# Pairwise-kernel graph layer with residual and layer norm: K transposed through DRAM instead of on TensorE

## The edit

K of pairs 0 to 14 is stored to a DRAM scratch, read back in blocks and turned by VectorE into SBUF; only the last pair's K is still turned by TensorE. The columns of `work` and `adj_off` are ordered by blocks of 32, so that both 128-row tiles lie in one run. The inverse norms are turned by VectorE and stored in 4 rows of 32 values for each tile. `proj_bank` has four banks, `kv_bank` two. VectorE still adds the diagonal to X (the centring). The lists of all engines are ordered anew. The diff, cut to its core:

```diff
         xq = sb("xq", [P, 2, 2 * WIDE])
         work = sb("work", [P, 2, 3, WIDE])
-        kt_hi = sb("kt_hi", [P, 2, NT, N], F32R)
-        kt_lo = sb("kt_lo", [P, 2, NT, N], F32R)
+        kt_hi = sb("kt_hi", [P, 2, NT, NT, P], F32R)
+        kt_lo = sb("kt_lo", [P, 2, NT, NT, P], F32R)
         x_spill = nc.dram_tensor("x_spill", [2, NT, P, WIDE], F32)
-        r_spill = nc.dram_tensor("r_spill", [2, P, NT], F32)
+        k_spill = nc.dram_tensor("k_spill", [2, NT, P, N], F32)
+        r_spill = nc.dram_tensor("r_spill", [2, NT, P], F32)
         y = sb("y", [P, 2, NT, D])
-        adj_off = sb("adj_off", [P, NT, NT, P])
+        adj_off = sb("adj_off", [P, NT, P // BLK, NT, BLK])
         ident = sb("ident", [P, P])
         junk_d = sb("junk_d", [P, 2, NT, P])
...
         floor = sb("floor", [P, 2, 2, NT])
         sums = sb("sums", [P, 2, 2, NT])
...
@@ -150,16 +165,17 @@
 
 
         bank = [ctx.enter_context(nc.psum_tensor(f"bank{i}", [P, WIDE], F32)) for i in range(8)]
-        proj_bank = bank[0:3]
-        kv_bank = bank[3]
+        proj_bank = bank[0:4]
         x_bank = bank[4:6]
-        kt_bank = bank[6:8]
+        kv_bank = bank[6:8]
 
 
         x_loaded = [sem(f"x_loaded{b}") for b in range(2)]
         blk_loaded = [sem(f"blk_loaded{b}") for b in range(2)]
...
         def tail_bank(b, t):
 
-            return (kv_bank, x_bank[0], x_bank[1], proj_bank[0])[2 * b + t]
+            return kv_bank[t] if b == 0 else proj_bank[t]
 
         def pbank(k):
 
-            return proj_bank[(PREP + k) % 3]
+            return proj_bank[(PREP + k) % 4]
 
...
@@ -306,15 +321,34 @@
                     sp.dma_start(xq[j * BLK:(j + 1) * BLK, b].rearrange("c (k f) -> c k f", f=P),
                                  cols).then_inc(xq_loaded[b], 16)
 
+            def spill_k(q, b):
+                if not live(q):
+                    return
+                sp.wait_ge(k_ready, upto(q, 4, 2 * b + 2))
+                sp.dma_start(k_spill[b].rearrange("h p f -> p h f"),
+                             wk(b, KER).rearrange("p (h f) -> p h f", h=NT)).then_inc(k_spilled[b], 16)
+
+            def return_k(q, b):
+                if not live(q):
+                    return
+                sp.wait_ge(k_spilled[b], 16 * (q + 1))
+                run = NT * BLK
+                for j in range(P // BLK):
+                    cols = k_spill[b].rearrange("h (i c) f -> c (h i) f", c=BLK)[:, :, run * j:run * (j + 1)]
+                    sp.dma_start(wk(b, COS)[j * BLK:(j + 1) * BLK].rearrange("c (k f) -> c k f", f=run),
+                                 cols).then_inc(kq_loaded[b], 16)
+
             def store_r(p, b):
-                sp.wait_ge(pool_steps, upto(p, 6, 3 * b + 1))
-                sp.dma_start(r_spill[b], rnorm[:, b]).then_inc(r_stored[b], 16)
+                sp.wait_ge(r_turned, upto(p, 2, b + 1))
+                for t in range(NT):
+                    sp.dma_start(r_spill[b, t].rearrange("(j c) -> j c", c=BLK),
+                                 rnormT[t::BLK, b]).then_inc(r_stored[b], 16)
 
             def spread_r(p, b):
                 if not live(p):
                     return
-                sp.wait_ge(r_stored[b], 16 * (p + 1))
-                sp.dma_start(r_row[:, b], r_spill[b].rearrange("p t -> (p t)").partition_broadcast(P)).then_inc(r_loaded[b], 16)
+                sp.wait_ge(r_stored[b], 32 * (p + 1))
+                sp.dma_start(r_row[:, b], r_spill[b].rearrange("t p -> (t p)").partition_broadcast(P)).then_inc(r_loaded[b], 16)
...
             for b in range(2):
                 load_blocks(0, b)
-            for h in range(NT):
-                sp.dma_start(adj_off[:, h],
-                             adj.rearrange("(t p) (h n) -> h p t n", p=P, n=P)[h]).then_inc(adj_loaded, 16)
+            sp.dma_start(r_row[:], adj.rearrange("(t p) m -> p t m", p=P)).then_inc(adj_loaded, 16)
             sp.dma_start(scal[:, 0:1], gate_logit.partition_broadcast(P)).then_inc(scal_loaded, 16)
...
@@ -341,17 +373,21 @@
 
                 q = p - 1
                 return_x(q, 1)
+                spread_r(q, 1)
+                load_blocks(p + 1, 1)
+                load_x(q, 0)
+                load_x(q, 1)
+                spill_k(q, 0)
                 load_blocks(p + 2, 0)
+                return_k(q, 0)
+                spill_k(q, 1)
                 store(q - 1, 0)
-                load_blocks(p + 1, 1)
-                spread_r(q, 1)
-                load_x(q, 0)
                 store(q - 1, 1)
-                load_x(q, 1)
                 spill_x(p, 0)
                 store_r(p, 0)
+                return_k(q, 1)
+                spread_r(p, 0)
                 return_x(p, 0)
-                spread_r(p, 0)
                 spill_x(p, 1)
                 store_r(p, 1)
...
@@ -405,11 +446,13 @@
                                         by_feature(w_parts[2][0][:, k]).bitcast(F32),
                                         ALU.subtract).then_inc(v_split, 1)
 
-            pool.wait_ge(adj_loaded, 16 * NT)
+            pool.wait_ge(adj_loaded, 16)
             for t in range(NT):
-                nc.gpsimd.affine_select(out=adj_off[:, t], in_=adj_off[:, t], compare_op=ALU.not_equal, fill=0.0,
-                                        base=-t * P, pattern=[[P, NT], [-1, P]],
-                                        channel_multiplier=1).then_inc(adj_ready, 1)
+                nc.gpsimd.affine_select(out=r_row[:, t], in_=r_row[:, t], compare_op=ALU.not_equal, fill=0.0,
+                                        base=t * P, pattern=[[-1, N]], channel_multiplier=1).then_inc(adj_cleared, 1)
+            pool.wait_ge(adj_cleared, NT)
+            nc.gpsimd.tensor_copy(adj_off[:].rearrange("p h j t a -> p (h j) t a"),
+                                  r_row[:].rearrange("p t (k a) -> p k t a", a=BLK)).then_inc(adj_ready, 1)
...
@@ -456,28 +499,19 @@
             def pair(p):
 
                 q = p - 1
-                layer_norm(q - 1, 1)
-                inverse_norms(p, 0)
-                floors(p, 0)
-                mean(q, 0)
-                inverse_norms(p, 1)
-                floors(p, 1)
-                mean(q, 1)
-                layer_norm(q, 0)
+                for b in range(2):
+                    mean(q - 1, b)
+                for b in range(2):
...
@@ -564,21 +598,28 @@
                     return
                 act.wait_ge(coef_steps, upto(q, 6, 3 * b + 3))
                 for t in range(NT):
-                    nc.scalar.activation(wk_h(b, GAUSS)[:, :, t], wk_h(b, GAUSS)[:, :, t], ACT.Copy,
+                    nc.scalar.activation(wk_row(b, GAUSS, t), wk_row(b, GAUSS, t), ACT.Copy,
                                          scale=coef[:, b, G, t:t + 1]).then_inc(gk_ready, 1)
 
             def kt_hi_part(q, b):
                 if not live(q):
                     return
-                act.wait_ge(kt_done, upto(q, 2, b + 1))
                 if live(q - 1):
                     act.wait_ge(out_done, upto(q - 1, 4, 2 * b + 2))
-                nc.scalar.copy(kt_hi[:, b], kt_bank[b][:].rearrange("p (t n) -> p t n", t=NT)).then_inc(kt_hi_ready, 1)
+                if is_last(q):
+                    act.wait_ge(kt_done, b + 1)
+                    nc.scalar.copy(kt_hi[:, b].rearrange("p t h n -> p h t n"),
+                                   x_bank[b][:].rearrange("p (h t n) -> p h t n", h=NT, t=NT)).then_inc(kt_hi_ready, 1)
+                else:
+                    act.wait_ge(kt_turned, upto(q, 2, b + 1))
+                    nc.scalar.copy(in_kt(kt_hi, b), wk(b, GAUSS)).then_inc(kt_hi_ready, 1)
...
@@ -596,35 +637,36 @@
                 q = p - 1
                 proj_hi_part(p, 0)
                 proj_hi_part(p, 1)
+                squares(q - 1, 0)
                 proj_hi_part(p, 2)
-                normalise(q - 1, 0)
                 proj_hi_part(p, 3)
-                gauss(q, 0)
+                proj_hi_part(p, 4)
+                gauss_scaled(q, 0)
                 squares(q - 1, 1)
-                proj_hi_part(p, 4)
                 proj_hi_part(p, 5)
-                gauss_scaled(q, 0)
                 proj_hi_part(p, 6)
                 proj_hi_part(p, 7)
                 gauss(q, 1)
+                normalise(q - 1, 0)
+                gauss_scaled(q, 1)
+                save_x(p, 0, 0)
+                save_x(p, 0, 1)
                 normalise(q - 1, 1)
                 kt_hi_part(q, 0)
-                turn_hi(p + 1, 1 - parity, 0)
-                save_x(p, 0, 0)
-                save_x(p, 0, 1)
-                gauss_scaled(q, 1)
                 save_x(p, 1, 0)
                 save_x(p, 1, 1)
-                kt_hi_part(q, 1)
+                if is_last(p):
+                    return
+                turn_hi(p + 1, 1 - parity, 1)
                 proj_hi_part(p, 8)
                 proj_hi_part(p, 9)
-                if is_last(p):
-                    return
-                squares(q, 0)
-                turn_hi(p + 1, 1 - parity, 1)
```

(280 more changed lines are left out.)

57 lines of the change are left out of this document (32 added, 25 removed).

## What the kernel has to compute

```
z_l, z_g, v = x @ W_lang.T, x @ W_grav.T, x @ W_V.T
zn  = z_l / max(norm(z_l), EPS)
A_l = max(zn @ zn.T, 0) * not_eye
d2  = max(sq + sq.T - 2 * z_g @ z_g.T, 0)      # sq: row sums of z_g * z_g
A_g = exp(-d2 / (2 * sigma * sigma)) * not_eye
K_l = row_stochastic(A_l * adj);  K_g = row_stochastic(A_g * adj)
K   = w_l * K_l + (1 - w_l) * K_g
out = layernorm(x + (K @ v) @ W_O.T)
```

## Where the time went without the edit

| | before |
|---|---|
| time, median of 3 runs | 718.86 us (718.19 to 719.19) |
| the profiled execution: time, span | 719.9 us, 717.8 us |
| TensorE (PE) busy | 695.8 us (97%) |
| VectorE (DVE) busy | 515.4 us (72%) |
| ScalarE (ACT) busy | 346.4 us (48%) |
| GpSimd (POOL) busy | 110.8 us (15%) |
| DMA: share of 16 engines, moved | 42.8% on the main queue, 90.75 MB |
| TensorE idle in 0 to 60 us / in 674 to the end | 5.2 us / 17.1 us |
| chain that ended last, by engine | PE 94%, DVE 2%, ACT 1%, DMA 1%, issue 1% |

### One profiled run, no edit

The page is one execution under the profiler, slowest core; times in us unless marked ns, Lnnn a source line. Parts: engine busy times, 40 slices in busy tenths (PEclk is TensorE's granted clock), DMA queues, the critical chain, the costliest instruction groups (busy, mean ns, idle before and its releaser), DMA issues.

```text
span 717.8 us, 10995 instructions
## 1 busy us (share of the span) xinstructions
PE 695.8 (97%) x3146; PEld 574.8 (80%) x3146; DVE 515.4 (72%) x1414; ACT 346.4 (48%) x643; POOL 110.8 (15%) x282
## 2 busy tenths in 40 slices
PE   8899999999999999999999999999999999999973
PEld 7688888888888888888888888888888888888852
DVE  4553877778777777777777777877777777876762
ACT  4333434536454544645545554644555463545445
POOL 3201001020111111020110111011110102011112
PEclk9999999999999999999999999999999999999998
DMA  9220634535453444544553444445344454353332
GB/s 286 51 60 30 154 104 118 154 112 147 148 153 115 143 136 124 153 123 125 144 141 124 128 136 152 123 128 153 125 145 126 124 153 124 96 154 96 65 86 99
DMA packets 105013, 90.75 MB, mean 126 GB/s; under 512 B 11040, under 2 KB 79136, under 8 KB 104992
## 3 DMA queue, kind: packets, MB, share of 16 engines
q1 hardware_dynamic: 104432, 88.93, 42.8%
q0 software_dynamic: 288, 1.05, 0.5%
q10 hardware_dynamic: 272, 0.52, 0.2%
HBM read 57.93 MB, written 32.54 MB: 126 GB/s over the span
## 4 chain that ended last, share of the span: by engine, by line
PE 94%; DVE 2%; ACT 1%; DMA 1%; issue 1%; POOL 0%; ACTq 0%; POOLq 0%; DVEq 0%
PE bank L951 90%; PE bank L1066 2%; PE bank L973 2%; DMA xs<-in_L_gnn_W_lang 1%; DMA out_y<-y 0%; ACT y L591 0%; DVE p_lo L679 0%; ACT m_hi L510 0%; DVE y L858 0%; ACT junk_a L583 0%; DVE m_lo L695 0%; DVE work L788 0%; DVE hT_raw L665 0%; ACT p_hi L500 0%; DVE hT_lo L673 0%
## 5 line engine op out<-in xcount | busy, mean ns | idle before, releaser
L951 PE MATMUL bank<-hT_lo,m_hi 128*128 128x512 f32 x512 | 168.0, 389 | 0.0
L543 ACT CAST p_hi<-bank 128x512 fp32r<-128x512 f32 x128 | 74.8, 584 | 127.9 <-PE bank L951 127.9
L738 DVE TENSOR_TENSOR p_lo<-bank,p_hi 128x512 fp32r<-128x512 f32 x128 | 87.7, 686 | 57.7 <-ACT p_hi L543 56.3
L951 PE MATMUL bank<-hT_hi,m_lo 128*128 128x512 f32 x320 | 124.5, 389 | 0.0
L951 PEld LDWEIGHTS bank<-hT_lo,m_hi 128*128 128x128 f32 x512 | 96.1, 188 | 20.0
L951 PE MATMUL bank<-p_hi,hT_hi 128*128 128x512 f32 x256 | 101.2, 395 | 0.0
L951 PE MATMUL bank<-wvo_hi,hT_hi 128*128 128x512 f32 x256 | 100.5, 393 | 0.0
L951 PE MATMUL bank<-wvo_lo,hT_hi 128*128 128x512 f32 x256 | 100.3, 392 | 0.0
L951 PE MATMUL bank<-wvo_hi,hT_lo 128*128 128x512 f32 x256 | 100.2, 392 | 0.0
L951 PE MATMUL bank<-p_lo,hT_hi 128*128 128x512 f32 x256 | 100.0, 390 | 0.0
L543 ACT CAST v_hi<-bank 128x512 fp32r<-128x512 f32 x64 | 37.6, 588 | 115.4 <-PE bank L951 115.4
(11 more groups left out here) (105 smaller groups left out, 1208.9 us busy)
## 6 DMA issues: line engine op xcount, KB each, us to landing
x_blk<-in_x SPq DMA_DIRECT2D x128, 128.0 KB, 3.0
x_nat<-in_x SPq DMA_DIRECT2D x32, 512.0 KB, 4.6
out_y<-y SPq DMA_DIRECT2D x32, 512.0 KB, 3.1
x_spill<-xs SPq DMA_DIRECT2D x30, 512.0 KB, 4.1
xq<-x_spill SPq DMA_DIRECT2D x120, 128.0 KB, 3.2
r_row<-r_spill SPq DMA_DIRECT2D x32, 128.0 KB, 4.2
work<-in_L_gnn_W_grav SPq DMA_DIRECT2D x2, 512.0 KB, 6.6
y<-in_L_gnn_W_O SPq DMA_DIRECT2D x2, 512.0 KB, 8.4
```

Source lines behind the costliest of these rows:

```text
L543: nc.scalar.copy(dst, src).then_inc(proj_hi, 1)
L738: nc.vector.tensor_tensor(dst, src, hi.bitcast(F32), ALU.subtract).then_inc(proj_ready, 1)
L951: last = pe.matmul(dst, lhsT, rhs, start=(n == 0), stop=(n == len(steps) - 1))
```

## Timing with the edit

The edit saved 1.7% of the run time.

| | before | after |
|---|---|---|
| time, median | 719.03 us (718.19 to 720.76, 4 runs) | 706.62 us (706.07 to 708.14, 4 runs) |
| ratio to before, 95% interval | | 0.9828 (0.9804 to 0.9852) |
| the profiled execution: time, span | 719.9 us, 717.8 us | 706.74 us, 705.0 us |
| TensorE busy | 695.8 us (97%) | 680.6 us (97%) |
| VectorE busy | 515.4 us (72%) | 528.7 us (75%) |

The account below looks back on a forecast made before the run. The prediction took TensorE to bound the kernel: 718.9 us less 10.8 for the turns and 1 for the tail gives 707 us; a likely wait of 0.1 us per pair makes it 709 us, range 704 to 716.

Parts of the forecast that it names:

- TensorE bounds the pair, and what leaves its list leaves the time: Mid-kernel pairs of 40.86 us: 176 wide matmuls, one start per 0.23 us, nearly fill TensorE, which waits for nobody.
- Two turns per pair at 0.36 us, 10.8 us in all: TensorE's pairs: four small transposes of each K cost 0.36 us; thirty batches lose them, saving 10.8 us.
- The tail gains 1 us: Tail: TensorE gets Gram transposes some 2.7 us earlier and has more products to fill VectorE's waits, counted as 1 us.
- Nothing for the start: Start of the kernel, before the pairs: no gain or loss was counted.
- VectorE's added turns fit in: VectorE in each pair: 0.62 us per batch, 1.2 us per pair, about 0.2 for norms; busy 31 of 41 us before.
- K's way through DRAM takes 9 to 10 us and comes in time: K's round trip: 4.1 us out, 1.8 to issue four reads, 3.2 back; K ready about 1 us before its product.
- A wait of 0.1 us per pair at the third projection: Start of the next pair: low part frees the third projection's bank with next to no slack; 0.1 us wait likely, so 709 us.
- the strongest rival: Queued 256-byte reads of K land 3 us later; pairs lose 0.3 us net, kernel near 723 us; chance of slower 0.08.

## Looking back

### Why the prediction was right in its time, and where it was not

The main cause of the faster kernel is that TensorE no longer turns K: it saves 0.97 us of every pair after the first. With blank transposes put back at the old places in the changed kernel, the pair took 40.86 us as before, not 39.89, and the kernel 720.58 us; with the turns of pairs 0 to 14 left out of the old kernel (so that K enters the product unturned), and nothing else of the change, the pair took 39.90 us and the kernel 704.78 us.

- *TensorE bounds the pair, and what leaves its list leaves the time.* Right. Its 176 wide matmuls start every 0.2266 us, 39.89 us in all, and TensorE waits for nobody in the middle of either kernel.
- *Two turns per pair at 0.36 us, 10.8 us in all.* Right mechanism, size too small. The forecast took the 0.36 us to the first wide matmul behind the transposes and left out that the next matmuls start late as well (0.31, 0.24 and 0.24 us apart). The pair's own difference is 0.97 us, 0.48 per turn, and 15 x 0.97 = 14.5 us.
- *The tail gains 1 us.* This step failed. From the first projection of the last pair to the end it took 68.49 us before and 71.69 after, although two turns of 0.48 us were gone from it. The forecast counted only that TensorE gets its Gram transposes earlier and has more products to fill its waits with. Most of the loss lay in ScalarE's list, where the squares of the batch before stood behind the last K's high part and so delayed the store which the last residual waits for. With these two steps in their old order the kernel took 703.31 us and this stretch 68.56 us.
- *Nothing for the start.* Also missed. Pair 0 began at 40.35 us instead of 42.81. Of these 2.46 us, 1.53 are the fourth bank: with three banks for the folded weights and the granted clock at 1.00 as well, the old kernel without its turns began pair 0 at 41.88 us. The other 0.93 us lie between two executions of the old start and are no gain of the change: the clock was 0.93 there in one and 1.00 in the other. The changed kernel with three banks at its start took 709.54 us against 706.62, and its clock was lower too (0.82 in that stretch).
- *VectorE's added turns fit in.* Right in the pairs. A turn of K took 0.70 us where 0.62 was forecast, and with two per pair VectorE was busy for 64.4 of 80 us (two pairs), against 62.5 of 82 before. In the tail they did not fit in: both turns of pair 14's K, 0.63 and 0.64 us, lie on the chain that ended last.
- *K's way through DRAM takes 9 to 10 us and comes in time.* Right in the outcome, too long in the parts: the write landed in 2.2 us and a read in 2.0, where the 4.1 and 3.2 us of the X transfers, twice as large, had been taken. What the forecast left out made up for it in one batch of two: the reads of batch 1 were issued 6.9 us after its write, behind other transfers of the queue, so its trip took some 10.5 us by an estimate from issue and landing times, and that of batch 0 some 6. That the sum of 9 to 10 came near batch 1 is luck. VectorE never waited for K in the middle of the kernel, and its low parts were ready 1.4 and 1.7 us ahead of the products.
- *A wait of 0.1 us per pair at the third projection.* It did not come: the bank was free some 0.6 us ahead. TensorE has no wait at all in the steady pair. That reads of K would land some 3 us late and make each pair longer, the strongest rival, did not come true either: the median read landed in 2.0 us and the slowest in 3.4.

That the forecast of 709 us came near 706.6 us is in part luck, as errors cancelled. In the profiled executions they were: 14.5 us from the turns instead of 10.8, about 2.5 instead of nothing at the start (0.9 of it the clock of one execution), no new waits instead of 2 us, and against them a loss in the tail of 4.2 us (3.2 net of the two turns) where a gain of 1 was put.

About 1.1 us of the tail's loss is only placed and not shown by a run: with ScalarE's order put right the stretch still takes 68.56 us, while the old kernel without its turns took 67.46. The chain that ended last goes, after the change, through VectorE's two turns of pair 14's K, through ScalarE's last copies of X, for which TensorE waits 1.14 us, and through the normalising of pair 14's first batch; before, the chain ran on TensorE until 35.2 us into this stretch, after only until 22.8 us. What each of them is worth was not tried.

The Trainium skill, VectorE: DVE Perf Modes, section The three transpose paths, says that VectorE's transpose turns 32x32 blocks on their own and not one 128x128 tile. The kernel agrees with it: K's blocks are put in place by the read from DRAM, in 64 KB pieces that land in 2.0 us, and VectorE's step of 702 ns turns only their insides. The same page of the Trainium skill, VectorE: DVE Perf Modes, section Rules for kernel authors, advises TensorE for a 128x128 transpose where PSUM will do as a target. Here the measurement decides the other way, as TensorE is the engine that bounds the pair: its 0.48 us per K were on the path of every pair, and VectorE's 0.70 us were not.

### What to carry to other kernels

Where one engine fills the period without a gap, time what an odd instruction costs it by taking the period with and without it, or by following the starts some five instructions past it; the first gap alone missed a quarter here. Check the deadlines of the other engines in the repeated part and then, separately, in the tail: there the orders are new, each step counts once, and an idle engine whose next step waits (ScalarE, 6.52 us) is the sign that a ready step behind it should go first. A small gain per repetition, 0.97 us, is worth more than 3 us in the tail only because it comes 15 times.

### What was not expected of the hardware

- Four 128x128 float32 transposes among 128x512 fp32r matmuls slow the matmuls behind them: the first starts its successor after 0.31 to 0.32 us and the next two after 0.24, against 0.2266 in the steady stream. It was the same with blank transposes of the identity, so neither the data nor a wait for them is the cause.
- At the start the granted clock differed between executions of the same instructions. Behind waits of TensorE of 0.45, 0.49 and 0.96 us, near 24 to 29 us of the timeline, it stayed at 1.00 in the changed kernel. In the kernel that differs from it only in ScalarE's two steps of the tail, it was 0.92 from 30 to 46 us, and wide matmuls were 0.43 us apart for 3 us, the level of 1.2 GHz and not 2.4. Pair 0 began 1.53 us later. The Trainium skill, TensorE: Matmul & The Clock Gate, section What's actually happening, says that the clock gate passes either half or all of the pulses, the lower state being the default. The spacings of 0.43 and 0.2266 us, 1.9 to 1, agree with that.
- The same occurs in the tail: after TensorE's wait of 3.3 us for VectorE, seven starts in a row of the changed kernel were 0.42 to 0.59 us apart instead of 0.23, so this wait cost more than its own length.
